# Pad edges that point at many rows of a gathered table, in place of one row

## The chip, the cores and the metric

The kernel runs on one core of one Trainium2 chip. The metric is the device time of one execution in microseconds (us). Three runs of the kernel before took 1222.88, 1220.75 and 1223.86 us; their median is 1222.88 us. The execution that the profiler recorded took 1222.76 us, and the span of its trace is 1221.0 us.

## What is computed

The reference is one layer of a graph network over 3125 nodes of 64 features and 53125 edges, with attention over each node's edges. Cut to what matters here:

```python
h = relu(layernorm(x))
feat = concatenate([h[src], edge_attr, h[dst]], axis=1)      # 64 + 16 + 64
scores = relu(feat @ W_att1.T + b_att1) @ W_att2.T + b_att2
alpha = softmax of scores over the edges with the same src
msg = segment_sum(alpha * (h @ W_lin.T + b_lin)[dst], src)
new_h = GRU cell of h and msg (W_ih, W_hh)
out = x + where(deg > 0, new_h, h)
```

## The kernel before

Nodes are put into 25 classes by `node % 25`; a node's place in its class is `lo` (0 to 124). The edges are sorted by the class of their source into tiles of 128 edges, one edge per lane (partition), and each class starts a new tile. With these inputs the 25 classes fill 430 tiles. The kernel always works on 440 (`TILES`), so the last 10 tiles hold no edge at all, and the last tile of each of the 25 classes holds 18 to 121 lanes without an edge. In all 440 x 128 - 53125 = 3195 slots are pads, 1280 of them in the last 10 tiles. This count follows from the inputs alone.

The work runs in four stages.

1. Start. SyncE (SP) loads sources, constants, edges and destinations. POOL (GpSimd) writes `pad_rows`, 110 columns of one pad row per lane (24 words of payload, then `C_LOCAL`, then `C_DST`). When it has done three writes (`pad_rows_ready` at 3), SP and ACT store `pad_rows` four times over the sorted table in HBM, `sorted_rows` (`fill_rows`, L339, semaphore `filled`). The loads of the remaining edges, of `x` and of the rest of the constants stand behind these stores in SP's queue. Meanwhile VectorE (DVE) computes for each edge its slot in the sorted table.
2. Sorting. For each of 416 columns of edges, POOL issues one indirect DMA that scatters 128 rows of 26 words into `sorted_rows` (L424). It starts when all four fills have landed (`filled` at 64) and the first payload is ready (`pay_ready`). The edges overwrite the pads where there are edges. Beside it the other engines make two tables in HBM: `src_table`, of which each tile needs one contiguous window, and `dst_table`, one row of 208 floats (832 bytes) per node.
3. The tiles. 55 turns of 8 tiles. For each tile POOL issues one indirect DMA (L438) that gathers, for each lane, the row of `dst_table` which the entry's word `C_DST` names, into one of six buffers `got`; four tiles share one semaphore (`gathered`). DVE adds the gathered rows to what TensorE (PE) made of the window (`hidden`, L1021; its first addition of four in a turn waits for the gathers of tiles 0 to 3 of the turn, its third for those of tiles 4 to 7), computes scores, maxima and sums over later turns, and so the last gather is followed by a tail of three more turns of the pipeline. A pad has `C_LOCAL` = -1, which matches no node, and its score is masked; what it gathers is not used in the result.
4. The update. Seven units of nodes go through the gates, on PE, DVE, ACT and POOL (L445, L450), and are stored.

All engines work through lists written out by hand in the code; there is no scheduler. POOL's list is: writes of the pads, clearing of `accs`, 416 scatters, 440 gathers, and the small operations of stage 4.

Of the kernel before, what the change touches and what calls it, by code (L numbers as in the profile page):

```python
# [13 lines left out]
P = 128  # L14
NODES = 3125
# [15 lines left out]
TILES = 440  # L31
# [3 lines left out]
C_LOCAL, C_DST = ATT, ATT + 1  # L35
# [12 lines left out]
AHEAD = 4  # L48
FILLS = 4
FADES = 3  # L50
EDGE_PIECES = (SPAN, 4 * SPAN, 12 * SPAN, COLS)
COLUMNS_AT = 3
TAB_OUT = 5
# [42 lines left out]
def gnn_kernel(nc, x, src, dst, rows, pack, out):  # L96
# [5 lines left out]
    with ctx:  # L102
# [3 lines left out]
        def sems(*names):  # L106
            return [ctx.enter_context(nc.semaphore(n)) for n in names]
# [28 lines left out]
        def eb(name, shape, dt=F32):  # L136
            return early.enter_context(nc.sbuf_tensor(name, shape, dt))

        pad_rows = eb("pad_rows", [P, TILES // FILLS, PAY], I32)
# [54 lines left out]
        def mb(name, shape, dt=F32):  # L194
            return middle.enter_context(nc.sbuf_tensor(name, shape, dt))
# [18 lines left out]
        fade_in = mb("fade_in", [LO, OCT])  # L214
        fade = [mb(f"fade{s}", [LO, OCT]) for s in range(FADES)]
        run_rest = mb("run_rest", [LO, OCT])
# [19 lines left out]
        src_in, dst_in, head_in, pack_in, x_in = sems("src_in", "dst_in", "head_in", "pack_in", "x_in")  # L236
        edges_in = sems(*[f"edges_in{n}" for n in range(len(EDGE_PIECES))])
        dve_step = sems("dve_step")[0]
# [10 lines left out]
        accs_cleared, pad_rows_ready, filled = sems("accs_cleared", "pad_rows_ready", "filled")  # L249
# [48 lines left out]
        def size(c):  # L298
            return CUTS[c + 1] - CUTS[c]

        def edge_piece(c):
            return next(n for n, end in enumerate(EDGE_PIECES) if CUTS[c + 1] <= end)

# [9 lines left out]
        def piece_of(tile):  # L313
            return next(n for n in range(1 + PIECES) if tile < entry_piece(n).stop)
# [4 lines left out]
        def unit(u):  # L319
            return slice(u * UNIT, min(HI, (u + 1) * UNIT))  # L320
# [25 lines left out]
        def _(sp):  # L346
# [4 lines left out]
            def load_edges(n):  # L351
                a = EDGE_PIECES[n - 1] if n else 0
                sp.dma_start(edges[:, a:EDGE_PIECES[n], :], rows_v[:, a:EDGE_PIECES[n], :]
                             ).then_inc(edges_in[n], 16)
# [55 lines left out]
        @block.gpsimd  # L410
        def _(pool):
            g = nc.gpsimd
            g.memset(pad_rows[:, :, C_LOCAL].bitcast(F32), -1.0).then_inc(pad_rows_ready, 1)
            g.memset(pad_rows[:, :, C_DST], 0).then_inc(pad_rows_ready, 1)
            g.memset(pad_rows[:, :, 0:C_LOCAL], 0).then_inc(pad_rows_ready, 1)
            g.memset(accs[:, :, :], 0.0).then_inc(accs_cleared, 1)
            pool.wait_ge(filled, 16 * FILLS)
            for c in range(CHUNKS):
                s = c % PAYS
                pool.wait_ge(pay_ready, c + 1)  # L420
                pool.nop(nofuse=True)
                for k in range(size(c)):
                    lanes = SPARE if CUTS[c] + k == FULL else P
                    g.indirect_dma_start(  # L424
                        sorted_rows,
                        bass.IndirectOffsetOnAxis(ap=addr[0:lanes, CUTS[c] + k:CUTS[c] + k + 1], axis=0),
                        pay[s][0:lanes, k, :], None).then_inc(scattered[s], 16)

            pool.wait_ge(tables_out, TABLES_OUT)
            for i in range(TURNS):  # L430
                s = i % GOTS
                pool.wait_ge(entries_in[piece_of(i * OCT)], 16)
                pool.wait_ge(entries_in[piece_of(i * OCT + OCT - 1)], 16)
                if i >= GOTS:
                    pool.wait_ge(scaled_ready, i - GOTS + 1)
                pool.nop(nofuse=True)
                for k in range(OCT):
                    g.indirect_dma_start(  # L438
                        got[s][:, k, :], None, dst_table,
                        bass.IndirectOffsetOnAxis(ap=entries[:, i * OCT + k, C_DST:C_DST + 1].bitcast(U32), axis=0)  # L440
                    ).then_inc(gathered[s][k // QUAD], 16)

            pool.wait_ge(none_f_ready, 1)
            pool.nop(nofuse=True)
            g.tensor_copy(none[:, :, :], none_f[:, :].unsqueeze(2).broadcast_to((LO, HI, D))).then_inc(none_ready, 1)  # L445
            for n in range(UNITS):
                at = unit(n)
                pool.wait_ge(new_ready, n + 1)
                pool.nop(nofuse=True)
                g.tensor_tensor(new_x[:, at, :], gate_n[:, at, :], xs[:, at, :], ALU.add).then_inc(new_x_ready, 1)  # L450

        @block.scalar
        def _(act):
# [92 lines left out]
            def fade_of(i):  # L546
                act.wait_ge(fade_from, i + 1)
                if i >= FADES:
                    act.wait_ge(acc_made, (i - FADES + 1) * OCT)
                s_.activation(fade[i % FADES][:, :], fade_in[:, :], ACT.Exp).then_inc(fade_ready, 1)  # L550

# [255 lines left out]
        def _(dve):  # L807
# [289 lines left out]
            def accumulate(i):  # L1097
# [4 lines left out]
                for k in range(OCT):  # L1102
# [3 lines left out]
                    if i * OCT + k:  # L1106
                        dve.wait_ge(acc_made, i * OCT + k)
                    v.scalar_tensor_tensor(out=acc[par][:, k, :], in0=before, scalar=fade[i % FADES][:, k:k + 1],  # L1108
                                           in1=sum_at[k // QUAD][:, k % QUAD, :], op0=ALU.mult, op1=ALU.add
# [177 lines left out]
```

## Time and profile before

| | us |
|---|---|
| median of three runs | 1222.88 |
| the profiled execution | 1222.76 |
| its span in the trace | 1221.0 |
| POOL busy in it | 871.7 |
| DVE busy | 737.8 |
| PE busy | 599.7 |
| ACT busy | 349.9 |

The scatters start at 23.2 us of the span, the first gather at 570.4 and the last at 1147.15; the last store is issued at about 1215 us. Idle time of POOL that is put down to "issue" is time in which it waited for nothing that the profile shows: the gap between one indirect DMA and the next. The queue q0 (software_dynamic) carries POOL's indirect DMAs, q1 those that SP issues, q10 those that ACT issues. The clock column of a row of stretches (PEclk) is the granted TensorE clock, 1.00 for 2.4 GHz and 0.50 for 1.2 GHz.

### The profile page before, as it was taken

The page shows a single profiled execution, that of the slowest core. Times are in us where ns is not written, and L with a number is a line of the kernel's source. Part 1 is how long each engine was busy: PE and PEld are TensorE (multiplying, and loading weights), DVE is VectorE, ACT ScalarE, POOL GpSimd, SP SyncE. Part 2 cuts the span into 40 slices and gives each one's busy share as a digit, 9 for nine tenths or more (in the row PEclk, how much of TensorE's full clock was granted, in tenths as well). Part 3 has the DMA queues.
Part 4 walks back from the last instruction along what each step waited for, and adds up shares of the span by engine and source line. Part 5 has one row for each costly group of instructions (what it writes and reads, how often), then busy time and mean ns, then how long its engine had stood idle before and what let it go on. Part 6 is the DMA issues. An engine that isn't in the chain of part 4 may idle for free.

```text
span 1221.0 us, 20835 instructions
## 1 busy us (share of the span) xinstructions
PE 599.7 (49%) x5439; PEld 489.1 (40%) x5439; DVE 737.8 (60%) x2964; ACT 349.9 (29%) x1391; POOL 871.7 (71%) x872
## 2 busy tenths in 40 slices
PE   0233121210000000001588888888888888889783
PEld 0010000000000000001577777777777777778672
DVE  8865233233131322100498898989989898898766
ACT  1122121211000000000154444445454454454342
POOL 3777777777777777776777777777777777777401
PEclk9999999999999999999798888878889788797765
DMA  9302101101000000003966666656656566666600
GB/s 305 101 11 57 34 19 37 46 10 46 10 10 10 11 10 11 10 11 94 326 167 173 167 172 165 173 160 180 171 154 180 152 167 173 172 167 166 90 2 26
DMA packets 105328, 126.52 MB, mean 104 GB/s; under 512 B 21294, under 2 KB 88716, under 8 KB 103802
## 3 DMA queue, kind: packets, MB, share of 16 engines
q1 hardware_dynamic: 70490, 69.82, 19.3%
q0 software_dynamic: 34432, 52.44, 17.7%
q10 hardware_dynamic: 288, 2.93, 0.6%
q8 instruction: 45, 0.74, 0.3%
q14 instruction: 73, 0.60, 0.2%
HBM read 107.55 MB, written 17.55 MB: 102 GB/s over the span
## 4 chain that ended last, share of the span: by engine, by line
POOL 70%; issue 22%; DVE 3%; PE 2%; DMA 1%; ACT 0%; POOLq 0%; DVEq 0%; ACTq 0%; SPq 0%
POOL got L438 36%; POOL sorted_rows L424 34%; PE psum L742 1%; DMA got<-dst_table,entries 1%; DVE picked L829 1%; PE psum L798 0%; DVE mix L1206 0%; PE psum L793 0%; DVE mix L1211 0%; DVE mix L1203 0%; DVE mix L1208 0%; ACT gate_n L622 0%; DMA entries<-sorted_rows 0%; DMA src_i<-in_src_dram 0%; PE psum L718 0%
## 5 line engine op out<-in xcount | busy, mean ns | idle before, releaser
L438 POOL DMA_INDIRECT got<-dst_table,entries x440 | 443.9, 1009 | 138.6 <-issue 133.8
L424 POOL DMA_INDIRECT sorted_rows<-pay,addr x416 | 415.8, 1000 | 144.4 <-issue 126.5
L698 PE MATMUL psum<-window,onehot_T 125*128 125x144 bf16 x1320 | 185.8, 259 | 34.1 <-DVE hidden L1021 23.7
L679 PE MATMUL psum<-ident_b,onehot 128*126 128x128 bf16 x440 | 53.6, 255 | 290.3 <-DVE onehot L1011 290.3
L701 PE MATMUL psum<-edge_w,feat_T 100*128 100x144 bf16 x1320 | 186.2, 259 | 0.0
L679 PEld LDWEIGHTS psum<-ident_b,onehot 128*126 128x126 bf16 x440 | 42.4, 165 | 296.5 <-DVE onehot L1011 291.8
L742 PE MATMUL psum<-scaled,onehot_f 128*125 128x65 f32 x880 | 134.7, 308 | 37.9 <-DVE acc L1108 35.5
L875 DVE TENSOR_TENSOR edge_rest<-edges,pay 128x256 f32<-128x256 f32 (+2 forms) x27 | 11.2, 413 | 226.5 <-ACT pay L465 226.5
L1021 DVE TENSOR_TENSOR hidden<-psum,got 128x288 f32<-128x288 f32 x220 | 99.4, 452 | 77.2 <-DMA got<-dst_table,entries 57.0
L742 PEld LDWEIGHTS psum<-scaled,onehot_f 128*125 128x125 f32 x880 | 124.3, 221 | 43.5 <-DVE acc L1108 40.7
L698 PEld LDWEIGHTS psum<-window,onehot_T 125*128 125x128 bf16 x1320 | 117.3, 115 | 41.4 <-issue 26.6
L668 PE MATMUL psum<-wp,hcT 65*128 65x480 f32 x50 | 48.5, 1073 | 168.6 <-ACT hcT L478 168.6
L701 PEld LDWEIGHTS psum<-edge_w,feat_T 100*128 100x128 bf16 x1320 | 122.9, 115 | 0.0
L1108 DVE SCALAR_TENSOR_TENSOR acc<-acc,fade,psum 125x65 f32<-125x65 f32 x440 | 120.7, 274 | 3.5 <-PE psum L742 1.4
L1028 DVE SCALAR_TENSOR_TENSOR weighed<-hidden,wp 128x144 bf16<-128x144 f32 x440 | 118.6, 306 | 0.2
L507 ACT ACTIVATE onehot_T<-psum 126x512 bf16<-126x512 bf16 x110 | 65.1, 592 | 136.6 <-PE psum L682 135.4
L465 ACT ACTIVATE pay<-edges 128x256 bf16<-128x256 f32 (+2 forms) x27 | 10.9, 405 | 320.9 <-DMA sorted_rows<-pay,addr 320.9
L668 PEld LDWEIGHTS psum<-wp,hcT 65*128 65x128 f32 x50 | 12.6, 312 | 193.0 <-issue 193.0
L1050 DVE TENSOR_REDUCE tops<-psum 125x4 f32<-125x512 f32 x110 | 74.7, 679 | 1.8 <-PE psum L722 1.8
L574 ACT ACTIVATE accs<-acc 125x65 f32 x440 | 70.4, 241 | 2.5 <-DVE acc L1108 1.3
L1011 DVE TENSOR_TENSOR onehot<-iota_b,local_b 128x1000 bf16<-128x1000 bf16 x55 | 65.6, 1195 | 0.0
L517 ACT ACTIVATE onehot_f<-onehot 128x500 f32<-128x500 bf16 x110 | 61.2, 603 | 0.9 <-issue 0.9
(187 smaller groups left out, 944.6 us busy)
## 6 DMA issues: line engine op xcount, KB each, us to landing
window<-src_table SPq DMA_DIRECT2D x440, 108.0 KB
got<-dst_table,entries POOLq DMA_INDIRECT x440
sorted_rows<-pay,addr POOLq DMA_INDIRECT x416, 2.1
entries<-sorted_rows SPq DMA_DIRECT2D x4, 1352.0 KB, 10.8
sorted_rows<-pad_rows SPq DMA_DIRECT2D x2, 1430.0 KB, 12.8
sorted_rows<-pad_rows ACTq DMA_DIRECT2D x2, 1430.0 KB, 14.1
src_table<-tab_split SPq DMA_DIRECT2D x5, 540.0 KB
dst_table<-tab_dst SPq DMA_DIRECT2D x5, 507.8 KB
```

The lines of the kernel that those rows point to most:

```text
L424: g.indirect_dma_start(sorted_rows, bass.IndirectOffsetOnAxis(ap=addr[0:lanes, CUTS[c] + k:CUTS[c] + k + 1], axis=0), pay[s][0:lanes, k, : ...
L438: g.indirect_dma_start(got[s][:, k, :], None, dst_table, bass.IndirectOffsetOnAxis(ap=entries[:, i * OCT + k, C_DST:C_DST + 1].bitcast(U32 ...
L574: ins = s_.activation(accs[:, bass.ds(at[k], 1), :], acc[i % 2][:, k:k + 1, :], ACT.Copy)
L679: t.transpose(onehot_ps[q][:, k % QUAD, :], onehot[i % TURNED][:, k, :], ident_b[:, :])
L698: t.matmul(o, onehot_T[i % TURNED][0:LO, k, :], window[par][0:LO, k, part * H1:(part + 1) * H1], start=(part == 0), stop=False)
L701: ins = t.matmul(o, feat_T[par][:, d, :], edge_w[:, part, e, :], start=False, stop=(part == PARTS - 1))
L742: ins = t.matmul(sum_at[q][:, k % QUAD, :], onehot_f[par][:, k, :], scaled[par][:, k, :], start=True, stop=True)
L1011: v.tensor_tensor(onehot[i % TURNED][:, :, 0:LO], iota_b[:, 0:LO].unsqueeze(1).broadcast_to((P, OCT, LO)), local_b[:, tiles].unsqueeze(2). ...
L1021: v.tensor_tensor(hidden[d][:, :, :], hidden_ps[d % 2], got[s][:, 2 * d:2 * d + 2, 0:H1], ALU.add).then_inc(hidden_read, 1)
L1028: st.mark(v.scalar_tensor_tensor(out=weighed[:, k, :], in0=hidden[d][:, e, :], scalar=0.0, in1=const("w2"), op0=ALU.max, op1=ALU.mult, acc ...
L1050: v.tensor_reduce(tops[:, q * QUAD:(q + 1) * QUAD], spread_at[q], AX.X, ALU.max).then_inc(top_made, 1)
L1108: v.scalar_tensor_tensor(out=acc[par][:, k, :], in0=before, scalar=fade[i % FADES][:, k:k + 1], in1=sum_at[k // QUAD][:, k % QUAD, :], op0 ...
```

## The change

The word `C_DST` of the pads, which was 0 in all of them, is written by POOL's `iota` in place of a `memset`. Lane p, column t of the 110 gets t + 23 p (`PAD_STEP` = (3125 - 110) // 128 = 23), from 0 to 3030. The same 110 columns are stored four times, so tile t of the table gets column t % 110. Within one tile the 128 lanes name 128 different rows.

```diff
+PAD_STEP = (NODES - TILES // FILLS) // P
...
             g.memset(pad_rows[:, :, C_LOCAL].bitcast(F32), -1.0).then_inc(pad_rows_ready, 1)
-            g.memset(pad_rows[:, :, C_DST], 0).then_inc(pad_rows_ready, 1)
+            g.iota(pad_rows[:, :, C_DST], [[1, TILES // FILLS]], base=0, channel_multiplier=PAD_STEP).then_inc(pad_rows_ready, 1)
             g.memset(pad_rows[:, :, 0:C_LOCAL], 0).then_inc(pad_rows_ready, 1)
```

The lines of the kernel after are one further down, for the new constant. POOL's list before, from its first instruction in this block to the first scatter; the names in brackets are the semaphores that a row waits for:

```order
L410 UNCONDITIONAL_BRANCH [waits barrier_Pool_Activation_PE_DVE_SP_gather]
L413 MEMSET pad_rows 128x110
L414 MEMSET pad_rows 128x110
L415 MEMSET pad_rows 128x110x24
L416 MEMSET accs 125x2210
L424 DMA sorted_rows<-pay,addr 56320x26 [waits filled,pay_ready]
```

And the same place of POOL's list after:

```order
L411 UNCONDITIONAL_BRANCH [waits barrier_Pool_Activation_PE_DVE_SP_gather]
L414 MEMSET pad_rows 128x110
L415 ISA
L415 IOTA pad_rows 128x110
L416 MEMSET pad_rows 128x110x24
L417 MEMSET accs 125x2210
L425 DMA sorted_rows<-pay,addr 56320x26 [waits filled,pay_ready]
```

```order
L445 CAST none<-none_f 125x1600 [waits none_f_ready]
L450 ISA
L450 TENSOR_TENSOR new_x<-gate_n,xs 125x256 [waits new_ready] x6
L450 TENSOR_TENSOR new_x<-gate_n,xs 125x64 [waits new_ready]
```

In the kernel after, the end of POOL's list has no such row:

```order
L446 CAST none<-none_f 125x1600 [waits none_f_ready]
L451 TENSOR_TENSOR new_x<-gate_n,xs 125x256 [waits new_ready] x6
L451 TENSOR_TENSOR new_x<-gate_n,xs 125x64 [waits new_ready]
```

So the reload has moved from behind the gathers to a place ahead of the second of the three writes that `pad_rows_ready` counts. The lists of the other engines are the same but for line numbers.

## Rows read from the trace of the kernel before

**Rows 1.** The page, the chain that ended last: shares of the span by engine.
```profile
POOL 70%; issue 22%; DVE 3%; PE 2%; DMA 1%; ACT 0%; POOLq 0%; DVEq 0%; ACTq 0%; SPq 0%
```
**Rows 2.** Groups of POOL: line, operation, count | busy us, mean ns | idle before, releasers.
```profile
L438 POOL DMA_INDIRECT got<-dst_table,entries x440 | 443.9, 1009 | 138.6 <-issue 133.8 <-DMA entries<-sorted_rows 4.8
L424 POOL DMA_INDIRECT sorted_rows<-pay,addr x416 | 415.8, 1000 | 144.4 <-issue 126.5 <-DVE pay L881 17.9
```
**Rows 3.** Timeline of POOL at the start.
```profile
0.88 0.38 POOL L414 MEMSET pad_rows<- 128x110 int32 x1
1.08 2.40 POOL L415 MEMSET pad_rows<- 128x2640 int32 x1
...
23.23 1.29 POOL L424 DMA_INDIRECT sorted_rows<-pay,addr  x1 [17.88 <-DVE pay L881]
```
**Rows 4.** Timeline of POOL: gathers of tiles 355, 423, 435 and 439.
```profile
1036.85 0.95 POOL L438 DMA_INDIRECT got<-dst_table,entries  x1 [0.30 <-issue]
...
1126.24 0.95 POOL L438 DMA_INDIRECT got<-dst_table,entries  x1 [0.30 <-issue]
...
1142.12 0.95 POOL L438 DMA_INDIRECT got<-dst_table,entries  x1 [0.30 <-issue]
...
1147.15 0.95 POOL L438 DMA_INDIRECT got<-dst_table,entries  x1 [0.30 <-issue]
```
**Rows 5.** DMA queues, 1148.2 to 1155.2 us: packets, MB, share of 16 engines.
```profile
q0 software_dynamic: 188, 0.39, 78.5%
```
**Rows 6.** DMA queues, 1000 to 1100 us.
```profile
q0 software_dynamic: 3691, 8.19, 30.4%
```
**Rows 7.** Timeline of DVE: start, us, instruction [idle before and releaser].
```profile
1039.84 0.46 DVE L1021 TENSOR_TENSOR hidden<-psum,got 128x288 f32<-128x288 f32 x1 [0.74 <-DMA got<-dst_table,entries]
...
1131.52 0.46 DVE L1021 TENSOR_TENSOR hidden<-psum,got 128x288 f32<-128x288 f32 x1 [0.76 <-DMA got<-dst_table,entries]
...
1142.07 0.46 DVE L1021 TENSOR_TENSOR hidden<-psum,got 128x288 f32<-128x288 f32 x1 [0.99 <-DMA got<-dst_table,entries]
...
1148.85 0.46 DVE L1021 TENSOR_TENSOR hidden<-psum,got 128x288 f32<-128x288 f32 x1 [3.25 <-DMA got<-dst_table,entries]
...
1155.19 0.46 DVE L1021 TENSOR_TENSOR hidden<-psum,got 128x288 f32<-128x288 f32 x1 [1.38 <-DMA got<-dst_table,entries]
```
**Rows 8.** The fills, L339: count, ns to issue min/median/max, first and last start; landing.
```profile
L339 ACTq DMA_DIRECT2D sorted_rows<-pad_rows x2: 366/408/451, 3.5 to 3.9; - x2
...
DMA to landing us min/median/max: 8.9/14.0/16.9
```
**Rows 9.** Timeline of DVE: the payloads of the first and the fourth group of columns.
```profile
22.13 0.23 DVE L881 TENSOR_TENSOR pay<-edge_rest,pay 128x64 bf16<-128x64 f32 x1 [0.24 <-ACT pay L471]
...
52.22 0.43 DVE L881 TENSOR_TENSOR pay<-edge_rest,pay 128x256 bf16<-128x256 f32 x1 [0.39 <-ACT pay L471]
```
**Rows 10.** The chain of waits: the fourth group's first scatter.
```profile
67.94 1.13 POOL sorted_rows L424
```
**Rows 11.** Timeline of POOL in stage 4.
```profile
1183.86 2.45 POOL L445 CAST none<-none_f 125x1600 int32<-125x1600 f32 x1 [35.75 <-DVE none_f L1185]
1191.32 0.72 POOL L450 TENSOR_TENSOR new_x<-gate_n,xs 125x256 f32<-125x256 f32 x1 [5.01 <-ACT gate_n L622]
```
**Rows 12.** Timeline of ACT at the start.
```profile
4.39 1.28 ACT L465 ACT_TABLE_LOAD   x1 [4.39 <-POOL pad_rows L415]
```
**Rows 13.** Stretches: PE, PEld, DVE, ACT, POOL busy; clock, DMA share, GB/s.
```profile
1146.00:1148.00 2.00, 0.12 (x2) 0.00 (x0) 0.00 (x0) 0.00 (x0) 1.70 (x2) 1.00 1.03 73
1158.00:1160.00 2.00, 0.82 (x11) 0.73 (x11) 1.57 (x12) 0.52 (x3) 0.00 (x0) 0.50 0.00 0
```
**Rows 14.** Timeline of PE near the last gathers.
```profile
1141.59 1.03 PE L742 MATMUL psum<-scaled,onehot_f 128*125 128x65 f32 x8
...
1149.45 0.52 PE L698 MATMUL psum<-window,onehot_T 125*128 125x144 bf16 x3 [3.33 <-DVE hidden L1021]
```
**Rows 15.** The chain of waits, a sum over tiles in the tail.
```profile
1162.81 3.55 PE psum L742 x16
```

## The prediction, on record before the run

> **What bounds the kernel now.** I read the chain that ended last, then the groups of POOL, then the queues and the timelines of the two places where the change can be felt. The chain is POOL for 70% and "issue" for 22% [rows 1]: nearly all of the span is POOL issuing indirect DMAs one after another. Within the scatters POOL waited for others once, 17.9 us for the first payload; within the gathers once, 4.8 us for the sorted entries at the start. All the rest of its idle time is issue [rows 2]. So what makes a gather land sooner in the middle of the run moves nothing: POOL goes on at about 1.3 us per tile whatever lands when, and DVE follows it. Two places remain: the start, up to the first scatter at 23.23 [rows 3], where the change adds work, and the end, behind the last gather, issued at 1147.15 [rows 4], where DVE and PE wait for what lands.
>
> **The last gathers.** The last 10 of the 440 tiles are pads alone, and each of their gathers reads row 0 of the table 128 times. From 1148.2 to 1155.2 POOL issues nothing more [rows 4] and hardly anything but these gathers is on the engines: q0 takes 78.5% of 16 engines for 7.0 us, that is 5.50 us of all engines, for 0.39 MB [rows 5]. A tile is 128 x 832 bytes = 0.1065 MB, so this is 3.66 tiles at 1.50 us each. From 1000 to 1100 q0 takes 30.4 us for 8.19 MB, 76.9 tiles at 0.40 us each, although q1 runs beside it [rows 6]. A gather of one row is 3.8 times as dear as one of scattered rows, and dearer than the 1.26 us (0.95 and a gap of 0.30, [rows 4]) in which POOL makes the next. So they queue: the last four are issued by 1147.15 + 0.95 = 1148.10, and DVE's addition that waits for them starts at 1155.19 [rows 7], 7.1 us later. The four before: issued by 1143.07, used at 1148.85, 5.8 us. DVE waited 0.99, 3.25 and 1.38 us for these three landings.
>
> With scattered rows I bound the time from the end of issue to the use by two additions that waited for gathers without pads: tiles 352 to 355, issued by 1037.80 and used at 1039.84, 2.0 us; tiles 420 to 423, issued by 1127.19 and used at 1131.52, 4.3 us [rows 7, 4]. I take 2.1, because window loads that could lengthen it have ended by then. The third addition of the last turn can then start at 1148.10 + 2.1 = 1150.2. Is DVE there in time? The first addition could start at 1143.07 + 2.1 = 1145.2, and DVE was free for it at 1148.85 - 3.25 = 1145.60, or 1144.6 when the 0.99 ahead of it goes too. From it to the third DVE worked 1155.19 - 1.38 - 1148.85 = 4.96 us, so DVE is ready at 1150.2 as well. The third addition starts at 1150.2 in place of 1155.19: **5.0 us earlier**. With 4.3 us to land it would be 1152.4, 2.8 us earlier. Behind it nothing else waits for a gather, so the tail of three turns moves as a whole.
>
> The 1915 pads in the last tiles of the classes cost too, but their DVE waits end in no wait of POOL [rows 2]: 0 us.
>
> **The start.** The iota in place of a memset of 0.38 us [rows 3] is of the same 110 words per lane; I put it at 0.4, somewhere from 0.2 to 1 us. Its row also brings the reload ahead of it. Before, `pad_rows_ready` is complete at 1.08 + 2.40 = 3.48, and the fills, issued from 3.5 to 3.9, land by 3.93 + 16.9 = 20.8 [rows 8]. The first payload ends at 22.13 + 0.23 = 22.36 [rows 9], and it is this that POOL waited for. So the fills have 1.5 us of cover: with a delay R of the pad rows they land at 20.8 + R, and the first scatter moves by R - 1.5 if R is above 1.5, and by nothing below. From there the shift goes through undiminished, for POOL's list has no slack [rows 2]. Behind the wait on SP the loads of edges, `x` and constants also move by R. The payload that these could delay, of the fourth group, ends at 52.65 and is first scattered at 67.94 [rows 9, 10]: 15 us of cover, enough. Queued behind the iota on POOL are the large memset, and the clearing of `accs`, which nobody needs soon.
>
> What does the reload cost? Before, it stands in stage 4 between the cast, which ends at 1183.86 + 2.45 = 1186.31, and the first addition of `new_x` at 1191.32; that addition followed ACT's result at once (its idle 5.01 us ended with gate_n, [rows 11]). So reload and first call fit into 5.0 us and were hidden; removing them there gains 0. The lower end is 0; the nearest row of something loaded for an engine is ACT's table load, 1.28 us [rows 12], which would stay covered. A reload of program code for POOL should be dearer than that and not above 5.0. I take 4.0 us, **2.5 us later** at the first scatter; the ends are 0 and 3.5 us.
>
> The Trainium skill, GPSIMD Engine Reference, section Instruction dispatch, states that the first call to a freshly loaded kernel pays a load of about 6 us. This case's trace does not agree: 5.01 us is all that there was. By the page's figure the shift would be 4.5 us and the total 1222.3, still no change that can be measured.
>
> **The sum.** 1222.76 (profiled execution) - 5.0 + 2.5 = 1220.3 us. The profiled execution lies 0.12 us below the median of the runs, so against the median this is -0.2%. A change of less than 0.3% (3.7 us) can't be told from none here; my forecast is inside it.
>
> **Rivals.** (a) The reload is covered. If it takes 1.5 us or less, as ACT's load does, the start does not move and the time is 1222.76 - 5.0 = 1217.8, faster by 0.4%. For it: it never showed in the trace. Against: it has only 1.5 us of cover and moves code. Chance 0.25.
>
> (b) TensorE's clock stays high. Its clock is 1.00 until 1148, where PE has stood nearly still for 2 us (0.12 us busy, [rows 13]) because of the 3.33 us wait for DVE [rows 14], and 0.50 through the tail. With landings in time this pause goes. Sixteen of L742 take 3.55 us at 1.2 GHz [rows 15], eight 1.03 us at 2.4 GHz [rows 14]: about 1.4 us per turn on the path, and three such turns with their other matmuls would give 3 to 7 us more, so 1214 to 1217. Against: PE would finish its part of the last full turn by about 1151 and then have little to do until the next scores, 4 us later; before, it was busy 0.82 of 2 us there even at half speed [rows 13]. So I expect the fall, only later, and the same tail. Chance 0.12.
>
> (c) Slower: the reload at the start is dearer than in stage 4, for example because nothing of the library has been used yet. It decides from R = 1.5 + 5.0 = 6.5 us, where the loss equals the gain; at R = 8 the time is 1222.76 - 5.0 + 6.5 = 1224.3, and from 10.2 the loss is above 0.3%. Against it stands the 5.0 us of stage 4. Chance 0.17 for R above 5.0, 0.05 of it beyond 10.2.
>
> (d) It is not the one row that is slow, or the spread rows are as slow: the last gathers land as late as before, and only the start's 2.5 us remain: 1225.3. For it: no row of before shows whole tiles of pads with other destinations. Against: the 0.40 us per tile beside it. Chance 0.08.
>
> My forecast has the rest, 0.38. Faster by over 0.3% are (a), most of (b) and a few cases of a cheaper reload: 0.40. Slower by over 0.3%: 0.05 of (c) and 0.02 of (d): 0.07. Within: 0.53. The range goes from 1214.5 ((a) with some of (b)) to 1224.3 ((c) at 8 us), which also holds 5.0 - 2.8 us less of gain and the spread of 3 us that the runs of before show.
>
> **What would show it.** The last addition that waits for a gather should start about 2 us after the end of the last issue, not 7; q0's cost per tile in the last 10 us should fall from 1.50 to about 0.4 us. The fills' landing and the gap ahead of the first scatter tell R: if the scatter starts at 23.2, (a) holds, near 25.7 the forecast, beyond 28 (c). The distance from the first scatter to the last gather, 1123.9 us, should stay within 1 us; if each indirect DMA were dearer or cheaper with the reloaded library, by 10 ns each, it would move by 8.6 us, and my account would be wrong. The clock between that last addition and the update decides (b).

## The result: 9.8 us faster, nearly twice what the landings give

The kernel after takes 1212.97 us (median of 6 runs, 1209.61 to 1216.49) beside 1222.8 us of the kernel before in the same runs: a ratio of 0.9914, 95% interval 0.9892 to 0.9936. On a second occasion it was 1213.36 us and 0.992 (0.9891 to 0.9949). The forecast was 1220.3 us with a range from 1214.5; the time lies 1.5 us below the range. The forecast of no measurable change was wrong.

The profiled execution took 1213.45 us, its span is 1211.6 us: 9.4 us less than the span before. Where they went, between points that both traces have:

| stretch | before | after | difference |
|---|---|---|---|
| start to first scatter | 23.23 | 23.29 | +0.06 |
| first to last scatter | 541.46 | 539.19 | -2.27 |
| last scatter to first gather | 5.67 | 5.79 | +0.12 |
| first to last gather | 576.78 | 574.13 | -2.65 |
| last gather's issue to the last addition that needs it | 8.04 | 2.63 | -5.41 |
| from there to the end | 65.8 | 66.6 | +0.8 |

The chain is made of the same parts as in [rows 1]:

```profile
POOL 70%; issue 22%; DVE 4%; PE 3%; DMA 1%; ACT 1%; POOLq 0%; DVEq 0%; ACTq 0%; SPq 0%
```

**The last gathers, after.** The timeline of POOL (the last gather), then that of DVE (the first and the third addition of the last turn), to be held against [rows 4, 7]:

```profile
1142.41 0.95 POOL L439 DMA_INDIRECT got<-dst_table,entries  x1 [0.30 <-issue]
```
```profile
1140.16 0.46 DVE L1022 TENSOR_TENSOR hidden<-psum,got 128x288 f32<-128x288 f32 x1 [1.30 <-DMA got<-dst_table,entries]
...
1145.04 0.45 DVE L1022 TENSOR_TENSOR hidden<-psum,got 128x288 f32<-128x288 f32 x1
```

The third addition has no bracket any more: DVE does not wait for the landing. It arrives when its own work is done, 2.63 us behind the start of the last issue. The first one still waits 1.30 us where it waited 3.25. The queue of POOL's DMAs from 1135.4 to 1143.4 us, when pads alone are gathered (packets, MB, share of 16 engines):

```profile
q0 software_dynamic: 325, 0.71, 34.1%
```

That is 2.73 us of all engines for 0.71 MB, 6.67 tiles at 0.41 us each. Before it was 1.50 us per tile of pads [rows 5] and 0.40 us per ordinary tile [rows 6]; a gather of pads has become an ordinary one.

**The start, after.** The timeline of POOL, against [rows 3]:

```profile
0.98 0.32 POOL L415 IOTA pad_rows<- 128x110 int32 x1
1.16 2.37 POOL L416 MEMSET pad_rows<- 128x2640 int32 x1
...
23.29 1.30 POOL L425 DMA_INDIRECT sorted_rows<-pay,addr  x1 [17.89 <-DVE pay L882]
```

The iota starts 0.10 us later than the memset it replaces, and the pad rows are complete at 3.53 in place of 3.48. The fills land 8.5 to 16.6 us after their issue, where it was 8.9 to 16.9. The reload that stands ahead of the iota costs no more than that 0.10 us here, and the scatters still wait for the payload, not for the fills.

**What nobody had on the list.** The groups of POOL, against [rows 2]:

```profile
L439 POOL DMA_INDIRECT got<-dst_table,entries x440 | 441.3, 1003 | 138.7 <-issue 133.1 <-DMA entries<-sorted_rows 4.9 <-DVE scaled L1094 0.6
L425 POOL DMA_INDIRECT sorted_rows<-pay,addr x416 | 413.5, 994 | 144.4 <-issue 126.5 <-DVE pay L882 17.9
```

Both means are 6 ns lower, scatters included, which never look at what a pad names. Rows two and four of the table, 4.9 us together, are these two groups. A mean is a weak sign, though: POOL's operations have occasional long ones (up to 2.2 us in these traces), and their number differs from one execution to the next. The unchanged kernel, profiled a second time in a later session, had 1003 ns as its mean gather in place of 1009, and 1121.5 us from the first scatter to the last gather in place of 1123.9. The median is the clearer sign. The line of one instruction group gives minimum, median and maximum in ns. The first two lines are of the kernel after, the second two of the unchanged kernel before in that second profile:

```profile
L425 POOL DMA_INDIRECT sorted_rows<-pay,addr x416: 867/958/2181, 23.3 to 562.5; - x139
L439 POOL DMA_INDIRECT got<-dst_table,entries x440: 942/946/1974, 568.3 to 1142.4; - x147
```
```profile
L424 POOL DMA_INDIRECT sorted_rows<-pay,addr x416: 867/967/2167, 23.2 to 564.9; - x139
L438 POOL DMA_INDIRECT got<-dst_table,entries x440: 949/953/1871, 570.6 to 1144.8; - x147
```

958 and 946 ns in place of 967 and 953. These pairs are what the experiments follow. The kernels before and after were each profiled twice, and their medians came out the same to 1 ns; every other kernel has one profile. From first scatter to last gather, the seven profiles with medians of 958 and 946 took 1116.7 to 1121.6 us, 1118.7 on average; the five with 967 and 953 took 1121.5 to 1126.1, 1123.6 on average. The ranges touch, and the averages are 5 us apart. That is less than 9 ns times 416 and 7 ns times 440, which make 6.8 us: the groups' busy time fell by less than the medians say.

### The profile page after: what moved, and what is told of

Read it like the earlier page. It is cut to its first block, busy times and chain, and to the rows that moved or that the text cites. A ratio compares the mean times of both kernels' runs of the same rounds, so it can differ in the third digit from the quotient of the medians.

```text
span 1211.6 us, 20835 instructions
## 1 busy us (share of the span) xinstructions
PE 601.3 (50%) x5439; PEld 491.0 (41%) x5439; DVE 737.6 (61%) x2964; ACT 350.0 (29%) x1391; POOL 866.8 (72%) x872
## 4 chain that ended last, share of the span: by engine, by line
POOL 70%; issue 22%; DVE 4%; PE 3%; DMA 1%; ACT 1%; POOLq 0%; DVEq 0%; ACTq 0%; SPq 0%
POOL got L439 36%; POOL sorted_rows L425 34%; PE psum L743 1%; DVE picked L830 1%; DVE mix L1207 0%; PE psum L719 0%; PE psum L794 0%; PE psum L723 0%; DVE mix L1212 0%; DMA entries<-sorted_rows 0%; DVE mix L1209 0%; DVE mix L1204 0%; ACT gate_n L623 0%; DMA got<-dst_table,entries 0%; DVE acc L1109 0%
## 5 line engine op out<-in xcount | busy, mean ns | idle before, releaser
L439 POOL DMA_INDIRECT got<-dst_table,entries x440 | 441.3, 1003 | 138.7 <-issue 133.1
L702 PE MATMUL psum<-edge_w,feat_T 100*128 100x144 bf16 x1320 | 188.9, 262 | 0.0
L669 PEld LDWEIGHTS psum<-wp,hcT 65*128 65x128 f32 x50 | 12.5, 311 | 193.9 <-issue 193.9
```

Of the source, the lines that this page charges most:

```text
L439: g.indirect_dma_start(got[s][:, k, :], None, dst_table, bass.IndirectOffsetOnAxis(ap=entries[:, i * OCT + k, C_DST:C_DST + 1].bitcast(U32 ...
L702: ins = t.matmul(o, feat_T[par][:, d, :], edge_w[:, part, e, :], start=False, stop=(part == PARTS - 1))
```

## The experiments

Ratios are to the kernel before in runs on the same chip, with the 95% interval. A gain in us behind a ratio is that share of the time of the kernel before.

### Is it the reload, or what the pads name?

The first four kernels ran together, on one chip. The kernel after once more:

> The changed kernel once more, on the chip of the next three. Theory A (the reload of POOL's library makes each indirect DMA cheaper): a median scatter of 958 ns and a median gather of 946 ns again, first scatter to last gather 1119 us, last gather's issue to its use 1.7 us, about 10 us faster than before. Theory B (the 7 to 9 ns come from the chip or the execution): these medians differ from one run to the next, or the kernel before shows them here too, and the gain is about 5 us.

Measured: 1213.36 us, 0.992 (0.9891 to 0.9949); medians 958 and 946. The kernel before with the reload alone:

```diff
...
+            g.load_library(library_config.standard)
             g.memset(pad_rows[:, :, C_DST], 0).then_inc(pad_rows_ready, 1)
```

> Kernel before with POOL's library reloaded ahead of the second write of the pads; all pads still name row 0. Theory A: medians of 958 and 946 ns, first scatter to last gather about 1119 us, the last addition still 7 us behind the last issue, in all about 5 us faster than before. Theory B: no difference from before (967 and 953 ns, 1123.9 us).

Measured: 1223.9 us, 1.0005 (0.9988 to 1.0023). The write behind the reload and the group of scatters:

```profile
0.97 0.29 POOL L416 MEMSET pad_rows<- 128x110 int32 x1
```
```profile
L426 POOL DMA_INDIRECT sorted_rows<-pay,addr x416: 869/967/2167, 23.2 to 564.3; - x139
```

The gathers have 953 ns. Theory A falls: the reload costs 0.1 us at the start and makes nothing cheaper. Theory B falls with it, for on one chip the kernel after has 958 and 946 ns again and this one has the 967 and 953 of the kernel before. Next, the pads spread without an early reload:

```diff
-            g.memset(pad_rows[:, :, C_DST], 0).then_inc(pad_rows_ready, 1)
             g.memset(pad_rows[:, :, 0:C_LOCAL], 0).then_inc(pad_rows_ready, 1)
+            pool.wait_ge(head_in, 16)
...
+            g.tensor_copy(pad_rows[:, :, C_DST], const("lane").broadcast_to((P, TILES // FILLS))).then_inc(pad_rows_ready, 1)
```

> The pads' destination is the lane number (128 different rows, side by side), written by a POOL copy from the constants, so that the reload stays at the end. Both theories on the landing: the last addition about 1.7 us behind the last issue, 5 us gained. Theory A: medians of 967 and 953 ns and 1123.9 us from first scatter to last gather, so 5 us faster than before in all. If spreading the pads itself makes each indirect DMA cheaper (theory C): 958 and 946 ns and 10 us.

Measured: 1214.04 us, 0.9927 (0.9904 to 0.995), as fast as after, medians 958 and 946. So theory A is wrong on this side too, and C was open. The first of the two kernels that ask which pads matter, as an edit of the kernel after:

```diff
-            g.iota(pad_rows[:, :, C_DST], [[1, TILES // FILLS]], base=0, channel_multiplier=PAD_STEP).then_inc(pad_rows_ready, 1)
+            g.memset(pad_rows[:, 100:110, C_DST], 0)
+            g.iota(pad_rows[:, 0:100, C_DST], [[1, 100]], base=0, channel_multiplier=PAD_STEP).then_inc(pad_rows_ready, 1)
```

> After, but the columns 100 to 109 of the pads (the last 10 tiles, and the ends of 2 of 25 classes) name row 0 again. My theory: the last addition is again 7 us behind the last issue, so 5 us of the gain are gone and only that of theory A stays, about 5 us faster than before. Rival: the pads at the ends of the classes cost as well, then less than 5 us are lost against after.

Measured: 1216.41 us, 0.9951 (0.9933 to 0.9968), medians 958 and 946. Last gather, and the third addition of the last turn:

```profile
1140.77 0.95 POOL L440 DMA_INDIRECT got<-dst_table,entries  x1 [0.30 <-issue]
```
```profile
1148.53 0.46 DVE L1023 TENSOR_TENSOR hidden<-psum,got 128x288 f32<-128x288 f32 x1 [1.53 <-DMA got<-dst_table,entries]
```

7.8 us again from one to the other. The wait is back, though all pads but those of the last ten tiles and of two class ends are spread.

### Each half alone

> Kernel before (all pads name row 0) with one iota on POOL into a tile that nobody reads, ahead of the second write of the pads. Theory D (once POOL has executed an operation other than memset, each later indirect DMA is 7 to 9 ns cheaper): median scatter 958, median gather 946 ns, first scatter to last gather about 1119 us, landing of the last gathers still 7 us, about 5 us faster than before. Theory C (what the pads name makes the indirect DMAs cheaper): 967 and 953 ns, no difference from before.

```diff
+        unused = eb("unused", [P, TILES // FILLS], I32)
...
+            g.iota(unused[:, :], [[1, TILES // FILLS]], base=0, channel_multiplier=23)
             g.memset(pad_rows[:, :, C_DST], 0).then_inc(pad_rows_ready, 1)
```

Measured: 1218.48 us, 0.9955 (0.9939 to 0.9972), 5.5 us faster than before with all pads at row 0. The third addition of the last turn is again 8.3 us behind the start of the last issue, so the gain is not in the landing. The medians are those of theory D, not of theory C:

```profile
L426 POOL DMA_INDIRECT sorted_rows<-pay,addr x416: 867/958/2182, 23.4 to 562.2; - x139
L440 POOL DMA_INDIRECT got<-dst_table,entries x440: 942/946/1860, 568.0 to 1140.2; - x147
```

> The pads name the row of their lane's number, written by ACT, so that POOL's list holds memsets alone ahead of its indirect DMAs. Theory D: 967 and 953 ns as before, last landing 1.7 us, about 5 us faster than before. Theory C: 958 and 946 ns, and about 9 us faster.

```diff
-            g.memset(pad_rows[:, :, C_DST], 0).then_inc(pad_rows_ready, 1)
...
+            act.wait_ge(head_in, 16)
+            s_.activation(pad_rows[:, :, C_DST], const("lane").broadcast_to((P, TILES // FILLS)), ACT.Copy).then_inc(pad_rows_ready, 1)
             act.wait_ge(pad_rows_ready, 3)
```

Measured: 1216.61 us, 0.9943 (0.9922 to 0.9965). The two groups, and the third addition of the last turn, which follows the last gather's issue at 1149.10 without a wait:

```profile
L423 POOL DMA_INDIRECT sorted_rows<-pay,addr x416: 862/967/2170, 23.0 to 564.1; - x139
L437 POOL DMA_INDIRECT got<-dst_table,entries x440: 949/953/1877, 569.9 to 1149.1; - x147
```
```profile
1151.73 0.46 DVE L1022 TENSOR_TENSOR hidden<-psum,got 128x288 f32<-128x288 f32 x1
```

This is the change without its by-product: 7.0 us (4.3 to 9.5), in which the 5.4 us of the last landing lie. Theory C falls: spread pads leave the medians at 967 and 953. The two halves, 5.5 and 7.0 us, add up to 12.5, which the intervals let agree with what both together gave: 9.8 and 9.2 us between the medians, 10.5 and 9.8 by the ratios. Next, the other kernel on which pads matter, again as an edit of the kernel after:

> After, but only columns 100 to 109 of the pads are spread (the last 10 tiles and the ends of 2 of 25 classes), by an iota; the other pads name row 0. The last landing is 1.7 us behind its issue, 5 us gained by that. If the ends of the classes give back anything (POOL's waits, or longer indirect DMAs where a landing is slow), this is slower than after, by what separates them; if they give nothing it is as fast as after.

```diff
-            g.iota(pad_rows[:, :, C_DST], [[1, TILES // FILLS]], base=0, channel_multiplier=PAD_STEP).then_inc(pad_rows_ready, 1)
+            g.memset(pad_rows[:, 0:100, C_DST], 0)
+            g.iota(pad_rows[:, 100:110, C_DST], [[1, 10]], base=100, channel_multiplier=PAD_STEP).then_inc(pad_rows_ready, 1)
```

Measured: 1213.68 us, 0.992 (0.9901 to 0.9939), no different from after, with 1696 of the 1915 pads at the ends of classes still on row 0. The third addition does not wait and starts 3.1 us behind the start of the last issue. Together with the kernel above that had it the other way, the gain by landing is that of the last ten tiles. The last kernel of this group is also an edit of the kernel after:

> All 128 lanes of a tile's pads name one row, another one for each column (28 times the column), in place of 128 rows. If reading one row many times within a gather is what is slow, the last gathers cost about 1.5 us of all engines per tile and the last landing is 7 us behind, about 5 us slower than after. If it is only row 0, or one row for all ten tiles, that is slow, the landing is 1.7 us and the time is that of after.

```diff
-            g.iota(pad_rows[:, :, C_DST], [[1, TILES // FILLS]], base=0, channel_multiplier=PAD_STEP).then_inc(pad_rows_ready, 1)
+            g.iota(pad_rows[:, :, C_DST], [[28, TILES // FILLS]], base=0, channel_multiplier=0).then_inc(pad_rows_ready, 1)
```

Measured: 1214.48 us, 0.9928 (0.991 to 0.9947). The time is that of after; the price of a tile came out between the two answers. The queue from 1134 to 1142.3 us:

```profile
q0 software_dynamic: 314, 0.71, 50.0%
```

4.15 us of all engines for 6.67 tiles, 0.62 us per tile: dearer than 0.41 with 128 rows, far from 1.5 with one row for all ten tiles. The third addition starts 2.8 us behind the end of the last issue and did not wait, so the landing took less than that. Many lanes of one gather on one row cost something, then, and something larger is added when all ten gathers name row 0. Whether that is because they name the same row while several are in flight, or because of row 0 itself, is not separated: no kernel here sends all ten to another single row.

### What sets the price of an indirect DMA

The theory now was that POOL's first operation other than a memset changes its state (D).

> Kernel before with one copy of 128 words on POOL into a tile that nobody reads, after 208 of the 416 scatters. Theory D (the state of POOL changes when it executes its first operation other than memset): scatters 1 to 208 have a median of 967 ns, scatters 209 to 416 of 958, and all gathers of 946; in all (208 x 9 + 440 x 7) ns = 5.0 us less, less about 0.3 us for the copy. Rival (the list of instructions as a whole, or its place in memory, sets the price): one level for all scatters.

```diff
+        unused = sb("unused", [P, 1], I32)
...
+                if c == 14:
+                    g.tensor_copy(unused[:, :], ones[:, 0:1])
```

Measured: 1223.09 us, 0.9963 (0.9945 to 0.998) on a chip where the kernel before took 1227.03 us. Medians 971 and 949. They are neither theory's numbers, but there is one level from first to last, as the rival has it: the scatters ahead of the copy have a median of 971, those behind it 972. The medians do not explain the time either: 4 ns more for 416 scatters and 4 ns less for 440 gathers cancel, and yet the kernel is 3.9 us faster between medians. That stays open. Since this kernel had moved tiles and been on another chip, four kernels ran together on a third one.

> The kernel before, profiled on the chip of the next three, to say which part of its indirect DMAs' duration is the chip's. If durations are the same on every chip: medians of 967 (scatter) and 953 ns (gather). If e9_copy_midway's 971 and 949 ns came from its chip: other values here when it is that chip.

Measured: 1222.87 us, 0.9996 (0.9981 to 1.0011); 967 and 953, shown above. The kernel below has 971 and 949 on this same chip, so it is not the chip.

> Kernel before with one copy of 128 words on POOL after 208 scatters, into a column of the constants that is no longer read, so that no tile moves. State theory: the first 208 scatters as in the kernel before on this chip, the rest 9 ns and the gathers 7 ns cheaper, about 5 us in all. List theory (the built list of instructions, or where things lie, sets one price for the whole run): one level for all scatters.

```diff
+                if c == 14:
+                    g.tensor_copy(const("away"), ones[:, 0:1])
```

Measured: 1220.76 us, 0.9981 (0.9959 to 1.0002). The group of scatters ahead of the copy and behind it:

```profile
L426 POOL DMA_INDIRECT sorted_rows<-pay,addr x207: 964/971/2165, 23.2 to 294.6; - x104
```
```profile
L426 POOL DMA_INDIRECT sorted_rows<-pay,addr x208: 870/972/1423, 297.2 to 565.9; - x104
```

The scatters ahead of the copy are already 4 ns dearer than in the kernel before, although what has been executed up to there is the same. The gathers have 949 ns. Theory D falls as it stands, a change of state at the copy. The level goes with the built program.

> Kernel before with one copy of 125 words on POOL ahead of all scatters, into a cell of accs that is zero anyway; no reload at the start, no new tile, all pads name row 0. State theory: 958 and 946 ns and about 6 us faster than before. List theory: any level, perhaps that of e11.

```diff
+            pool.wait_ge(accs_cleared, 1)
+            pool.wait_ge(head_in, 16)
+            pool.nop(nofuse=True)
+            g.tensor_copy(accs[:, 0, 0:1], const("before", LO)[:, 0:1]).then_inc(accs_cleared, 1)
...
-            act.wait_ge(accs_cleared, 1)
+            act.wait_ge(accs_cleared, 2)
```

Measured: 1218.81 us, 0.9962 (0.9946 to 0.9978); 962 and 949. A third level for the same kind of operation in another place.

> Kernel before with the tile of 128 words that e9_copy_midway added, and no copy: all later tiles lie 4 bytes (or one aligned step) further. If the places of the tiles set the durations: the 971 and 949 ns of e9_copy_midway. If not: the values of the kernel before.

```diff
+        unused = sb("unused", [P, 1], I32)
```

Measured: 1222.49 us, 0.9993 (0.9978 to 1.0007); 967 and 953. The shift of the tiles that this one tile makes does not do it.

The next three, and the kernel before beside them, had one run each. Their times say little, for runs of one kernel differ by several us; they are there for the medians.

> Kernel before with one unused iota as the very last operation in POOL's list, behind everything. If the price of an indirect DMA hangs on which operations the list holds, wherever they stand: a level other than 967 and 953 ns. If it hangs on what stands ahead of the indirect DMAs: 967 and 953 ns.

```diff
+            g.iota(const("away").bitcast(I32), [[1, 1]], base=0, channel_multiplier=23)
```

Measured: 1219.44 us, beside 1225.42 for the kernel before.

```profile
L424 POOL DMA_INDIRECT sorted_rows<-pay,addr x416: 867/962/2181, 23.2 to 562.8; - x139
L438 POOL DMA_INDIRECT got<-dst_table,entries x440: 944/949/1878, 568.5 to 1143.5; - x147
```

With one more operation that runs when all indirect DMAs are over, they are 5 and 4 ns cheaper. No state built up within the execution can do that. A state left by the execution before it is not excluded by this kernel.

> Kernel before with one more memset of 110 words per lane into an unused tile at the start. If any added operation ahead of the indirect DMAs changes their price: another level. If only operations other than memset do: 967 and 953 ns.

```diff
+        unused = eb("unused", [P, TILES // FILLS], I32)
...
+            g.memset(unused[:, :], 7)
```

Measured: 1225.02 us; 971 and 957. So a memset counts too, and it made them dearer.

> Kernel before with an unused iota as the last operation ahead of the scatters, behind the clearing of accs, where e7_unused_iota had it ahead of two memsets. If it is the iota's place that makes 958 and 946 ns into the 962 and 949 of e12_copy_early_in_place: 962 and 949. If it is the kind of operation: 958 and 946.

```diff
+        unused = eb("unused", [P, TILES // FILLS], I32)
...
+            g.iota(unused[:, :], [[1, TILES // FILLS]], base=0, channel_multiplier=23).then_inc(accs_cleared, 1)
+            pool.wait_ge(accs_cleared, 2)
...
-            act.wait_ge(accs_cleared, 1)
+            act.wait_ge(accs_cleared, 2)
```

Measured: 1218.63 us; 960 and 949. The gathers have the value of the place theory, the scatters lie halfway between the two. What remains is: in these traces each built list of POOL's operations has one median per kind of indirect DMA, for the whole execution, and the lists differ by a few ns. What in a list does so (the place of the code, its fetching, something laid out when the program is loaded) is open. The number of entries is not enough: the kernel with the reload alone has the same list as the kernel after but for a memset where that has the iota, and stays at 967 and 953.

## Why the prediction was wrong

- **What bounds the kernel: right.** POOL's issue from the first scatter to the last gather, and no wait of it for the landing of a gather. That the ends of the classes give nothing was right as well: without 1696 of their 1915 pads spread, the time was the same.
- **The last gathers: right, 5.4 us for 5.0.** The price per tile of pads fell from 1.50 to 0.41 us. From the end of the last issue to the use it is 1.7 us where I took 2.1, and DVE, not the landing, decides now, as the working had it to within 0.4 us.
- **The start: a mis-sized term.** "I take 4.0 us, 2.5 us later at the first scatter" measured 0.06 us. The reload cost at most 0.1 us in two kernels, the kernel after and the one with the reload alone, and none of it reached the first scatter. My argument for a dear one was a ceiling, the 5.0 us of idle time that had covered it [rows 11], and I placed the value near the ceiling though nothing in the trace pushed it there; the same row is just as good with 0. With this term at 0 the forecast is rival (a), 1217.8 us, and the kernel that has just that, written by ACT, took 1216.61.
- **"The distance from the first scatter to the last gather, 1123.9 us, should stay within 1 us": the step that failed.** The working took POOL's price per indirect DMA as fixed. The distance fell by 4.8 us, with medians of 958 and 946 ns in place of 967 and 953. I had written that a change of 10 ns per indirect DMA would ruin the account, and gave it no chance among the rivals. The by-product is worth 5.5 us (3.4 to 7.5) alone, so even rival (a) was too high by about that. The range was missed through this term. From the forecast to the profiled execution, 1220.3 to 1213.45, it is 4.8 us of the distance, 2.4 of the start, 0.4 of the landing, less 0.8 in the tail. "Within 1 us" was also too sharp a sign, for the unchanged kernel's own two profiles are 2.4 us apart; only the medians and the average of many profiles tell the two levels apart. Why POOL's list sets the level stays open.
- **Rival (b), the clock: no, as forecast, but by another way.** I expected the fall to 1.2 GHz to come later. It came earlier with respect to the last gather's issue, at 1142.41:

```profile
1140.00:1142.00 2.00, 1.03 (x13) 0.85 (x13) 1.78 (x12) 0.31 (x2) 1.70 (x2) 0.92 0.38 99
1142.00:1144.00 2.00, 2.00 (x8) 0.92 (x8) 1.97 (x9) 1.55 (x6) 1.05 (x2) 0.50 0.23 65
```

  The columns are as in [rows 13]. A mean clock of 0.92 in the first stretch is 1.7 us at 1.00 and 0.3 us at 0.50, so it fell near 1141.7. In the stretch from 1148 to 1150 of the kernel before the mean is 0.65, so it fell near 1148.6, behind the last issue. In both kernels PE had paused shortly ahead of the fall: here it is busy 1.03 of 2 us in the first stretch and had stood still for 1.41 us up to 1140.77, behind DVE's wait for the first landing; it is busy throughout the second. The tail is at 1.2 GHz as before, and 0.8 us longer; what lengthened it was not looked for.
- **Rivals (c) and (d): no.** The start did not move, and the spread rows did land faster.
- **The Trainium skill's load of about 6 us at a first call (GPSIMD Engine Reference, Instruction dispatch)** does not show here: with reload and iota POOL was 0.1 us later than with a memset. By that page the total would have been 1222.3.

## What to carry to other kernels

Filler entries of a gather should name different rows where something waits for them: ten gathers of one row each cost 3.7 times the engine time of ordinary ones. Behind the last issue that was paid in full, 5.4 us; at the ends of the classes, in the middle of POOL's work, it cost nothing. In a kernel that issues hundreds of operations of one kind on the engine that bounds it, read their median before and after any edit of that engine's list, however small: 9 ns for each scatter and 7 for each gather came with about half of this result. And where the trace gives only a ceiling for a cost, as the 5.0 us for the reload, nothing is as good a guess as the ceiling; here it was at most 0.1 us.

## What the runs showed of the hardware that was not expected

- The reload of POOL's library ahead of the iota: iota started at 0.98 us where a memset had started at 0.88, memset behind a bare reload at 0.97.
- The median of one indirect DMA on POOL took six pairs of values by the list of POOL's operations (one profile for each list but those of the kernels before and after): scatter/gather 958/946 (iota or copy among the first writes), 960/949, 962/949, 967/953 (the kernel before, the bare reload, ACT's write, an added tile), 971/949 (copy midway), 971/957 (one more memset).
- 128 lanes on one row, another row for each gather: 0.62 us of all engines per 0.1065 MB; one row for ten gathers: 1.50; 128 rows: 0.41.
